# A graph layer on one core: bank pairs for the transposes, a spread second projection, and 2 MB loads in the last parts

## The edit

- Front: the transposes of h alternate between two pairs of banks (`h_tr`, and `x_tr` once it is free); a quarter's transposes come before, and its projection after, the use of two pieces of the first chunk; ScalarE's order changes, and its copy of h for the projection walks the bank in another order.
- Second projection: one bank at a time, after chunks 1, 1, 2, 2, 3, 3, 5 and 6 of group 6, and not four banks after chunk 5 and four after chunk 6. The store of group 5 is issued after six of the eight banks were copied out.
- Last parts: the third and fourth chunk of the first part are loaded in halves of 2 MB; the direct pieces are 8, 9, 10 (before: 8 to 11); in the tail 5, 7 and the second half of piece 14 (before: 6 and 7). The roots of the two parts (h @ W1.T) have banks of their own and are made during the first part.

```diff
+        h_banks = [h_tr, x_tr]
+        roots = [x_tr[0], p_mm[0], p_mm[1]]
...
-        TAIL_DIRECT = (6, 7)
+        PART_DIRECT = (8, 9, 10)
+        TAIL_DIRECT = (5, 7)
         CLOSED = 8
+        HALF_DIRECT = (RING - 2) * PIECE + HALF
-        FOLDS = 2 * (RING - CLOSED) - 2
+        FOLDS = 2 * (RING - CLOSED) - 3
+        HALVES = SLOTS // 2
+        MAKES = [(1, 0), (1, 6), (2, 1), (2, 7), (3, 2), (3, 3), (5, 4), (6, 5)]
...
+                for i in range(2):
+                    at = i * CHUNK // 2
+                    sp.dma_start(slot(k)[:, at:at + CHUNK // 2], last_chunks[0, ahead - NCH][:, at:at + CHUNK // 2]
+                                 ).then_inc(part_landed[2 * (ahead - NCH - HALVES) + i], 16)
...
-                    nc.scalar.copy(proj[:, at:at + C].rearrange("f (s q) -> f q s", s=S),
-                                   h_tr[b][:, :].rearrange("f (q s) -> f q s", s=S)).then_inc(hp_ready, 1)
+                    nc.scalar.copy(proj[:, at:at + C].rearrange("f (s q) -> f s q", s=S),
+                                   h_banks[c % 2][b][:, :].rearrange("f (q s) -> f s q", s=S)).then_inc(hp_ready, 1)
...
+            x_out(2)
             square(2)
-            x_out(2)
+            x_out(3)
             root_of_var(1)
             hp_out(0)
+            square(3)
             h_out(0)
             p_out(0)
-            x_out(3)
-            square(3)
             root_of_var(2)
             hp_out(1)
             h_out(1)
+            root_of_var(3)
             p_out(1)
-            root_of_var(3)
...
-            act.wait_ge(out_stored, 16 * (LAST - 1))
-            for f in range(CH * BPC):
-                hp_last(f)
-            for f in range(CH * BPC):
-                act.wait_ge(projected_last, f + 1)
-                nc.scalar.copy(proj_last_bank(f), p2_banks[f % 4][:, :]).then_inc(proj_last_ready, 1)
+            copy_aggregate(WHOLE - NP)
+            copy_quarters(LAST - 2)
+            act.wait_ge(out_stored, 16 * (LAST - 2))
+            for n in range(7):
+                hp_last(MAKES[n][1])
+            for n in range(6):
+                proj_last_out(n)
+            act.wait_ge(finished, LAST)
+            act.dma_start(out[LAST - 2], x_t[:, (LAST - 2) * C:(LAST - 1) * C]).then_inc(out_stored, 16)
+            act.wait_ge(out_stored, 16 * (LAST - 1))
+            hp_last(MAKES[7][1])
+            proj_last_out(6)
+            proj_last_out(7)
...
             for c in range(CH):
                 pe.wait_ge(h_ready, c + 1)
-                if c >= 1:
-                    pe.wait_ge(h_t_ready, c * BPC)
-                transposes(c, xh, h_tr, h_transposed)
-                project(c)
+                if c == 1:
+                    pe.wait_ge(x_t_ready, 3 * BPC)
+                if c >= 2:
+                    pe.wait_ge(h_t_ready, (c - 1) * BPC)
+                transposes(c, xh, h_banks[c % 2], h_transposed)
 
                 if c == 1:
                     pe.wait_ge(x_t_ready, CH * BPC)
+                    pe.wait_ge(proj_ready, BPC)
                     pe.wait_ge(slot_landed[0], landed(0, 0))
                     aggregate(0, 0)
+                    aggregate(0, 1)
                 if c == 2:
-                    aggregate(0, 1)
-            for i in range(2, S):
-                last = aggregate(0, i)
-            last.then_inc(pieces_used, S)
+                    aggregate(0, 2)
+                    aggregate(0, 3).then_inc(pieces_used, S)
+                project(c)
...
                 whole_chunk(LAST - 1, k)
-                if k == NCH - 3 or k == NCH - 2:
-                    for f in range((k - NCH + 3) * 4, (k - NCH + 3) * 4 + 4):
-                        project_last(f)
+                for n, (after, _) in enumerate(MAKES):
+                    if after == k:
+                        project_last(n)
...
+                if j == 6:
+                    root_term(slice(LAST * C, LAST * C + PC), PC, roots[1])
+                    root_term(slice(LAST * C + PC, NG * C), PC, roots[2])
...
-                if at == TAIL_DIRECT[0] * PIECE:
-                    degrees_part(ring[:, at:at + width], first=True)
-                if width == QUARTER:
+                for j in TAIL_DIRECT:
+                    if at <= j * PIECE < at + width:
+                        degrees_part(piece(j), first=(j == TAIL_DIRECT[0]))
+                if width == QUARTER or at == HALF_DIRECT:
                     degrees_on(ring[:, at:at + width])
                 last = aggregate_part(at, width)
                 if i == 0:
-                    pe.wait_ge(finished, LAST + 1)
-                    root_term(slice(LAST * C, LAST * C + PC), PC)
                     pe.wait_ge(pieces_added, WHOLE + RING)
                     degrees_part(acc[:, :], final=True).then_inc(acc_read, 1)
...
                     degrees_part(acc[:, :], final=True).then_inc(acc_read, 1)
+                if at == (CLOSED + 1) * PIECE:
                     pe.wait_ge(finished, LAST + 2)
-                    root_term(slice(LAST * C + PC, NG * C), PC)
-                if at == (CLOSED + 1) * PIECE:
                     add_quarters_part(LAST + 1)
```

More of the change, by code:

```diff
@@ L28, in gnn_layer @@
     DIRECT = 4
-    PART_DIRECT = 2
     CH = 4
@@ L92, in gnn_layer @@
         x_banks = [x_tr, [agg, deg]]
-        root = x_tr[0]
+        h_banks = [h_tr, x_tr]
+        roots = [x_tr[0], p_mm[0], p_mm[1]]
         quarters = x_tr[1]
@@ L164, in gnn_layer @@
         tail_landed = [sem(f"tail_landed{i}") for i in range(len(TAIL))]
-        TAIL_DIRECT = (6, 7)
+        PART_DIRECT = (8, 9, 10)
+        TAIL_DIRECT = (5, 7)
         CLOSED = 8
+        HALF_DIRECT = (RING - 2) * PIECE + HALF
         WHOLE = LAST * NP
-        FOLDS = 2 * (RING - CLOSED) - 2
+        FOLDS = 2 * (RING - CLOSED) - 3
+        HALVES = SLOTS // 2
+        part_landed = [sem(f"part_landed{i}") for i in range(2 * (SLOTS - HALVES))]
+        MAKES = [(1, 0), (1, 6), (2, 1), (2, 7), (3, 2), (3, 3), (5, 4), (6, 5)]
         FOLDED = WHOLE + RING + CLOSED + FOLDS + 1
@@ L191, in _ @@
                 ahead = k + SLOTS
-                reload(LAST - 1, k, chunks[LAST - 1, ahead] if ahead < NCH else last_chunks[0, ahead - NCH])
+                if ahead < NCH + HALVES:
+                    reload(LAST - 1, k, chunks[LAST - 1, ahead] if ahead < NCH else last_chunks[0, ahead - NCH])
+                    continue
+                sp.wait_ge(pieces_used, (LAST - 1) * NP + (k + 1) * S)
+                sp.wait_ge(pieces_added, (LAST - 1) * NP + (k + 1) * S)
+                for i in range(2):
+                    at = i * CHUNK // 2
+                    sp.dma_start(slot(k)[:, at:at + CHUNK // 2], last_chunks[0, ahead - NCH][:, at:at + CHUNK // 2]
+                                 ).then_inc(part_landed[2 * (ahead - NCH - HALVES) + i], 16)
             for i, (at, width) in enumerate(TAIL):
@@ L261, in hp_out @@
                     at = c * CW + b * C
-                    nc.scalar.copy(proj[:, at:at + C].rearrange("f (s q) -> f q s", s=S),
-                                   h_tr[b][:, :].rearrange("f (q s) -> f q s", s=S)).then_inc(hp_ready, 1)
+                    nc.scalar.copy(proj[:, at:at + C].rearrange("f (s q) -> f s q", s=S),
+                                   h_banks[c % 2][b][:, :].rearrange("f (q s) -> f s q", s=S)).then_inc(hp_ready, 1)
             def h_out(c):
-                copy_out(c, h_transposed, h_tr, h_t, h_t_ready)
+                copy_out(c, h_transposed, h_banks[c % 2], h_t, h_t_ready)
             def p_out(c):
@@ L302, in copy_quarters @@
                 nc.scalar.copy(quarters_sb[:, :], quarters[:, :]).then_inc(quarters_read, 1)
-            with act.Fori(0, LAST - 1) as g:
+            with act.Fori(0, LAST - 2) as g:
                 copy_aggregate(g * NP + NP)
@@ L316, in hp_last, with proj_last_out @@
                     nc.scalar.copy(dst[:, i], src[:, f % 2 * 2 + i]).then_inc(hp_last_ready, 1)
-            act.wait_ge(out_stored, 16 * (LAST - 1))
-            for f in range(CH * BPC):
-                hp_last(f)
-            for f in range(CH * BPC):
-                act.wait_ge(projected_last, f + 1)
-                nc.scalar.copy(proj_last_bank(f), p2_banks[f % 4][:, :]).then_inc(proj_last_ready, 1)
+            def proj_last_out(n):
+                act.wait_ge(projected_last, n + 1)
+                nc.scalar.copy(proj_last_bank(MAKES[n][1]), p2_banks[n % 4][:, :]).then_inc(proj_last_ready, 1)
+            copy_aggregate(WHOLE - NP)
[7 more added lines that the diff above has]
+            act.dma_start(out[LAST - 2], x_t[:, (LAST - 2) * C:(LAST - 1) * C]).then_inc(out_stored, 16)
+            act.wait_ge(out_stored, 16 * (LAST - 1))
+            hp_last(MAKES[7][1])
+            proj_last_out(6)
+            proj_last_out(7)
             copy_aggregate(WHOLE)
@@ L421, in rest_of_group, with finish @@
                                past=S if k + 1 == direct else 0)
-            def finish(n, columns, aggregated, ready):
```

(69 more changed lines are left out.)

## The program it belongs to

```python
h = maximum(layernorm(x), 0)                 # no affine
deg = sum(adj, axis=1, keepdims=True)
agg = adj @ h / maximum(deg, 1.0)
out = x + relu(h @ W1.T + agg @ W2.T)
```

## Baseline

| what | before |
|---|---|
| median of the runs | 652.2 us |
| the profiled execution: its time, its span | 653.9 us, 652.1 us |
| busy: TensorE, VectorE, ScalarE | 557.9 us (86%), 560.3 us (86%), 51.4 us (8%) |
| DMA, mean over the span | 418 GB/s for 272.88 MB |
| chain that ended last | DMA 52%, TensorE 39%, VectorE 6% |

### One profiled run, no edit

One profiled execution on the slowest core, in us unless ns is written; L12 is line 12 of the kernel. 1 busy time (PEld: TensorE's weight loads), 2 busy tenths in 40 slices (PEclk: granted clock), 3 DMA queues, 4 the chain that ended last, 5 costly groups with the idle time before them and its releaser, 6 DMA issues.

```text
span 652.1 us, 6433 instructions
## 1 busy us (share of the span) xinstructions
PE 557.9 (86%) x2644; PEld 190.6 (29%) x2644; DVE 560.3 (86%) x309; ACT 51.4 (8%) x84; POOL 3.0 (0%) x21
## 2 busy tenths in 40 slices
PE   4789999878798787878798697986988889999996
PEld 3643332222222222222222132221322224523332
DVE  6799897988989699896998969799697987959897
ACT  5640000000000000000000000000000042200000
POOL 1000000000000000000000000000000000000000
PEclk9699999899898998999999998998998979999999
DMA  9999999999999999999999999999999999999991
GB/s 356 430 403 412 425 438 430 422 434 440 426 440 430 430 430 434 426 430 442 426 434 432 432 426 438 426 438 430 432 426 437 426 432 434 429 432 421 423 416 66
DMA packets 13006, 272.88 MB, mean 418 GB/s; under 512 B 1729, under 2 KB 1985, under 8 KB 4033
## 3 DMA queue, kind: packets, MB, share of 16 engines
q1 hardware_dynamic: 11376, 270.54, 96.8%
q10 hardware_dynamic: 1616, 2.16, 0.9%
HBM read 270.60 MB, written 2.10 MB: 418 GB/s over the span
## 4 chain that ended last, share of the span: by engine, by line
DMA 52%; PE 39%; DVE 6%; ACT 1%; issue 1%; SPq 0%; DVEq 0%
DMA ring<-adj 52%; PE agg L532 22%; PE x_tr L555 6%; PE agg L543 5%; DVE lead L478 3%; PE p_mm L507 2%; PE x_tr L596 1%; DVE acc L401 1%; PE x_tr L564 1%; DMA proj<-x 1%; ACT proj L262 1%; PE h_tr L495 1%; PE h_tr L516 1%; DVE proj L359 1%; PE p_mm L516 1%
## 5 line engine op out<-in xcount | busy, mean ns | idle before, releaser
L532 PE MATMUL agg<-ring,proj 128*64 128x512 f32 x1792 | 407.7, 610 | 50.1 <-DMA ring<-adj 50.1
L401 DVE TENSOR_TENSOR acc<-acc,ring 128x2048 f32<-128x2048 f32 x141 | 323.2, 2292 | 43.8 <-DMA ring<-adj 38.9
L532 PEld LDWEIGHTS agg<-ring,proj 128*64 128x64 f32 x1792 | 126.9, 140 | 326.3 <-issue 248.1
L401 DVE TENSOR_TENSOR lead<-lead,ring 128x2048 f32<-128x2048 f32 x46 | 105.4, 2292 | 18.3 <-DMA ring<-adj 16.8
L555 PE MATMUL x_tr<-ring,ones 128*32 128x512 f32 x224 | 31.1, 705 | 20.0 <-DMA ring<-adj 20.0
L543 PE MATMUL agg<-ring,x_t 128*64 128x512 f32 x192 | 43.3, 596 | 1.4 <-issue 0.7
L298 ACT COPY agg_sb<-agg 128x512 f32<-128x512 f32 x9 | 5.3, 586 | 446.4 <-PE agg L532 406.1
L429 DVE RECIPROCAL tmp_sb<-tmp_sb 128x512 f32<-128x512 f32 (+1 forms) x9 | 27.0, 2998 | 0.3
L401 DVE TENSOR_TENSOR lead<-ring 128x2048 f32<-128x2048 f32 x9 | 20.6, 2290 | 3.1 <-DMA ring<-adj 2.6
L543 PEld LDWEIGHTS agg<-ring,x_t 128*64 128x64 f32 x192 | 13.4, 137 | 29.3 <-issue 27.4
L401 DVE TENSOR_TENSOR acc<-lead,ring 128x2048 f32<-128x2048 f32 x9 | 20.6, 2289 | 0.5 <-issue 0.2
(11 more groups left out here) (75 smaller groups left out, 154.6 us busy)
## 6 DMA issues: line engine op xcount, KB each, us to landing
ring<-adj SPq DMA_DIRECT2D x56, 4096.0 KB, 28.9
ring<-adj_parts SPq DMA_DIRECT2D x4, 4096.0 KB, 26.7
ring<-adj_parts SPq DMA_DIRECT2D x4, 2048.0 KB, 20.3
ring<-adj_parts SPq DMA_DIRECT2D x6, 1024.0 KB, 23.4
proj<-x SPq DMA_DIRECT2D x4, 512.0 KB, 5.8
out<-x_t ACTq DMA_DIRECT2D x7, 256.0 KB, 14.3
ring<-adj_parts SPq DMA_DIRECT2D x3, 512.0 KB, 25.8
ring<-adj_parts SPq DMA_DIRECT2D x2, 256.0 KB, 21.9
```

The source lines that it names most:

```text
L401: nc.vector.tensor_tensor(to[:, :], so_far[:, :], piece(j), ALU.add).then_inc(pieces_added, grown)
L532: last = nc.tensor.matmul(agg[half * D:(half + 1) * D, :], proj_of((k * S + i) * TP + t), at[:, t, half, :], start=(k == i == t == 0), sto ...
```

## Forecast, written ahead of the run

The load queue was taken to set the pace over most of the span; 652.2 - 1.2 (front gap) - 4.0 (last parts: 3.8 from TensorE's start, 0.2 from a half fold) = 647.0 us, between 644.8 and 650.6.

## Timing with the edit

New time over old: 0.9962, so close to no change.

| what | before | after |
|---|---|---|
| median of 6 runs each | 652.02 us (651.11 to 653.14) | 649.62 us (649.43 to 649.78) |
| ratio | | 0.9962, 95% interval 0.9949 to 0.9975 |
| the profiled execution: its time, its span | 653.9 us, 652.1 us | 649.43 us, 647.6 us |
| busy: TensorE, VectorE, ScalarE | 557.9, 560.3, 51.4 us | 554.0, 561.3, 49.0 us |
| DMA, mean over the span | 418 GB/s | 421 GB/s |

The change makes the kernel 2.4 us faster; 5.2 us were forecast. The two traces differ by 4.5 us in span, nearly twice the difference of the medians. The trace of before is of an execution 1.9 us over that kernel's median, while the trace of after lies at its kernel's median.

What follows compares the result with a forecast made beforehand.

Steps and rivals of the forecast that it cites:

- a gap in the loads at the front: Loads at 40 to 50 us: issuing the first reload earlier closes a gap of about 1.2 us and moves all later landings.
- the 3.8 us: First part chunk: TensorE, 3.8 us behind its landing, would start at the landing, its degree sum coming 3.8 us sooner.
- the estimated 41: Front: VectorE's three adds become the later condition for the first reload, at about 41 us instead of 47.49.
- The half fold: Tail: one half fold of 1.24 us goes from VectorE to TensorE, nearly as late there, so counted as 0.2 us.
- The way to slower: Store issued some 20 us later holds the eighth projection; TensorE enters parts 2 us later, 654.4 us; slower outcome's chance 0.07.

## Looking back

### Why the prediction had the side right and the size wrong

The forecast was 652.2 - 1.2 - 4.0 = 647.0 us: 1.2 from a gap in the loads at the front, and 4.0 from the last parts, 3.8 of it because TensorE was to start them 3.8 us sooner and 0.2 for half a piece's adds moved from VectorE to TensorE. Measured were 649.62 us, 2.4 us less than before (ratio 0.9962, interval 0.9949 to 0.9975).

The main cause of the miss is that the 3.8 us were worth nothing. With the second projection spread over earlier chunks, and nothing else changed, the kernel took 651.99 us (ratio 0.9992, interval 0.9979 to 1.0005). In an execution near the median TensorE was only 1.0 us late, and a wait for a later landing swallowed that. The 2.4 us came from the two other parts of the change, which had been counted as 1.4 us: with the second projection alone put back in the changed kernel they gave 3.2 us (649.22 against 652.38 us; ratio 0.9953, interval 0.9936 to 0.9969). So terms that were too small made up for some of the error, and that was luck.

**What carried the gain.** The front gave 1.7 us when changed alone (650.66 us against 652.34) and cost 0.9 when put back in the changed kernel. The first reload is issued at 38.50 us, not 47.49, the DMA share from 40 to 50 us rises from 0.88 to 1.02, and the first part lands earlier. The last parts' new division of the degree sums and roots gave 2.0 us alone (650.46 us) and cost 1.0 when put back; beside the adds moved, counted as 0.2, the prediction gave it no term. Its trace shows where 1.3 of the 2.0 us come from (span 648.8 against 650.1 us). TensorE makes the two roots, 1.13 us, before the third chunk of the first part (which now comes in two halves), does not wait for that chunk, and sums the first part's degrees at 615.28 us, not 615.91. The end then comes 33.5 us later and not 34.2, since VectorE has half a piece less to add (1.24 us), TensorE has no root to make there (0.70 us), and TensorE's sums end last and not VectorE's adds. The other 0.7 us are not explained.

**The front: right, a little small.** 1.2 us was read from the DMA share of the gap, and the loads did bound what followed: with the front alone changed the first part landed at 568.32 us, 1.3 sooner than the 569.64 of the kernel before near its median. VectorE's adds released the first reload, as foreseen, at 38.50 us and not at the estimated 41.

**The last parts: the step that failed is "TensorE comes 3.8 us late, so it will start, and end, 3.8 us sooner".** It failed three times.

1. The 3.8 us was no property of the kernel. The one trace read was of an execution of 653.9 us, 1.9 over the median. In it the granted clock was 0.50 in the first 3 us of the degree sum of group 6, which took 6.48 us, and TensorE worked without a wait from there to the parts and could not make it up. In two more traces of the same kernel, of 651.85 and 651.89 us, the sum took 3.64 us, the part started 1.0 us behind its landing, and the spans were 650.1 against 652.1 us. So 2.8 of the 3.8 us was not there to be won from a median run. Set against that one trace the change looks as forecast (span 4.5 us shorter, the first part's degrees 3.9 us sooner), but that is the doing of the one execution traced. The table of times showed that it took 653.9 us against a median of 652.2; its rows were read as if they were the median's.

2. The start was not on the path. In those two traces TensorE, 1.0 us late at the start, waited again, 1.04 and 1.00 us, for the third chunk of the first part, until 589.01 and 589.06 us. With only the second projection spread it started the part at its landing, and went on with the third chunk at 588.93 us, again after a wait for it; the first part's degrees came at 615.83 us against 615.91. The earlier start had also turned work into a wait, and a wait can cost the clock: TensorE waited 2.72 us for the first landing and then needed 7.07 us, not 5.37, for its first 24 matmuls. That used up the lead by itself, but at full clock TensorE would only have waited longer for the third chunk (about 2 us by these numbers, an estimate, and not 0.27). The Trainium skill, "TensorE: Matmul & The Clock Gate", Part 1, says that this clock is gated by how busy the engine has been recently, and that how many matmuls run slow at a kernel's start varies from run to run. The traces here show such a difference after a wait within the kernel: a granted clock of 0.50 in one execution of the changed kernel and 1.00 in another, in the 3 us after waits of 2.73 and 2.72 us.

3. Beyond the 1.0 us by which the change is faster than the front alone (649.62 against 650.66), none of the rest shows in the traces, since there the last landings set the end. Five traces with the changed last parts show TensorE ahead by different amounts at the first part's finish, and nearly the same end:

| kernel | first part's degrees at | last wait for a landing ends at | span |
|---|---|---|---|
| the change | 614.12 | none (half of piece 14 begun at 636.88) | 647.6 |
| the change, with the second projection put back | 613.63 | 636.82, after 0.26 | 647.6 |
| the change, second trace | 613.05 | 637.18, after 1.19 of waiting | 648.0 |
| two idle matmuls before the parts | 612.91 | 637.04, after 0.86 | 647.8 |
| the three roots moved before the parts | 611.51 | 637.08, after 1.29 | 647.9 |

From that point the end is 10.7 to 10.8 us away in each (647.9 - 637.08 = 10.8): TensorE's sums of the last 1.5 pieces, VectorE's finish, and the store. The time of TensorE's start, on which the prediction spent its largest term, is in this sum only when TensorE comes later than the landing. In the kernel before it still was: there the same point at 617.98 and 615.91 went with spans of 652.1 and 650.1 us, because VectorE's folds ran without a wait for a landing up to the end.

**Why the parts do not add up.** Changed alone, the front, the second projection and the last parts give 1.7, 0.35 (within its interval nothing) and 2.0 us, 4.0 together; the change gives 2.4. The difference is about as large as the intervals together, but the front and the last parts also cost less when put back (0.9 and 1.0 us) than they gave alone. My reading, for which the runs show the overlap and the waits but not each share: earlier landings help as long as the folds behind them also end earlier, and fewer folds help as long as the landings allow it. Together the two have met: in the changed kernel's first trace TensorE begins the second half of piece 14 at 636.88 us, in the four others at 636.82 to 637.18 after waiting for it. That two terms which share one end were added, and not taken as the later of two, is the error of form behind the third point.

**The half fold, counted as 0.2 us.** Its own worth was not measured alone. Given back to VectorE together with the old place of the second projection, it made no difference (649.85 against 649.76 us for the change, on one chip).

**The way to slower** was a late store of the fifth group's rows. It landed in time: ScalarE waited 13.85 us, and the eighth projection was done before the last chunk of group 6. The prediction's 654.4 us for that case do not follow from the 2 us that it named (652.2 + 2 = 654.2).

**Still open.** With two idle matmuls in the wait before the parts the changed kernel had the lowest median, 648.72 us (ratio 0.9937, interval 0.9923 to 0.9952). Three of its five runs (648.58 to 648.72) are shorter than every run of the change (649.20 at the least), two are not, and the one traced was the longest. So a better version than the change is not shown, nor is it shown that the last landings leave no room for one. What divides the runs of the kernel before is shown for three traces only, and the range of the kernel with the projection alone moved (650.61 to 653.22 us) is not explained.

### What to carry to other kernels

Before rows of a profile go into a sum, set the profiled execution's own time beside the median; where it is above, look for a stretch whose matmuls are slower than the same matmuls elsewhere in the trace, and take that stretch's lateness out of what a change can win. When engines and loads end together, a saving is the smaller of the lead it makes and the distance to the next landing that the engine must wait for, up to the last one, so find these landings first and count what stands behind them. Ask of work moved out of a busy stretch whether the engine will wait there instead.

### What the runs showed of the hardware

TensorE's clock after a wait was not the same from one execution to the next: after 2.72 and 2.73 us of waiting the same 24 matmuls took 5.37 us at a granted clock of 1.00 and 6.82 us with a clock of 0.50 in the first 3 us; after 3.29 and 3.23 us the same 32 matmuls took 3.64 and 6.48. Of the six traces with a wait of 2.72 or 2.73 us before these 24 matmuls, five show 6.82 to 7.07 us; of the ten with an idle time of 0.73 to 0.81 us there, all show 5.37. Loading the third and fourth chunk of the first part in halves of 2 MB, and not as 4 MB, left the time as it was (649.62 and 649.52 us).
